# Centred products for every norm, layer-norm scale folded into the weights, and q and k rotated before they are normalised

### Which function is being tuned?

```python
def _layernorm(x, eps=1e-05):
    return (x - mean(x)) / sqrt(var(x) + eps)

h = _layernorm(x) * (1 + ca) + sa
x_in, z = split(h @ W_in.T);  x_in, z = tanh(x_in), sigmoid(z)
dt = sigmoid((x_in @ W_x.T)[..., :1] * W_dt + b_dt);  a = exp(-softplus(dt))
y = scan(h_t = a_t * h_{t-1} + (1 - a_t) * x_t)
x = x + ga * (_layernorm(y * z) * gamma + beta + h)
x0 = x
x = _layernorm(x) * (1 + cb) + sb
for l in range(2):                       # _layer
    q, k, v = split(shift_token(x) @ wqkv[l])          # 8 heads of 64
    q = l2norm(q) * q_scale[l];  k = l2norm(k) * k_scale[l]
    q = q * cos * scale + rotate_half(q) * sin * scale
    k = k * cos / scale + rotate_half(k) * sin / scale
    x = x + local_attention(8 * q, k, v) @ wo[l]       # windows of 64
    h = shift_token(x)
    h = _layernorm(h) * ln_g[l] + ln_b[l]
    a, g = split(h @ w1[l] + b1[l])
    x = x + (a * gelu(g)) @ w2[l] + b2[l]
out = x0 + gb * x
```

### What was edited?

The mean product now uses the identity less 1/128 (`centre`), so that PSUM holds the deviation itself; the subtractions are gone, squares and the following products read PSUM, and those products (`b_xn1`, `b_xn2`, `c_z`) run on VectorE. `w1` is multiplied by `ln_g` once for each layer (`w1_fold`), `ln_b @ w1` is added to `b1` once for each layer (`b1_mm`, `b1_set`), and the layer norm's own scale and offset step (`c_aff`) is gone. q and k are rotated straight from the projection's PSUM banks (`rot_u`, `rot_w`, all of them now on VectorE), added up on GpSimd or VectorE (`rot`), and multiplied by 1/norm last, q and k apart (`q_unit`, `k_unit`), on GpSimd 22 times and on VectorE 10 times. The buffer `qk_n` is gone; `qk_u` and `rn` are doubled. A projection's banks are free after `rot_w`. The lists of all four engines are new: TensorE has 11 idle products where it had 14, and GpSimd's lists begin as shown. On VectorE the list runs `b_xn2.0 b_hB.0 b_x1.1 w1_fold.0 b_a.2 b_w.2 b1_set.0 b_scan.2 b_g.2 rot_u1.0 rot_w1.0 rot_u0.0 rot_w0.0 b_a.3 qk_ss0.0` at the first unit.

```diff
...
     "gpsimd": """
-        b_xh.0 b_xn1.0 b_xh.1 b_xn1.1 b_xn1.2 b_xh.2 b_xh.3 rot_set.0 b_xn2.1 b_xn2.2 rot1.0 b_xn1.3 rot_w1.1
...
+        b_xh.0 b_xh.1 rot_set.0 b_xh.2 rot1.0 rot0.0 b_xh.3 k_unit1.0 k_unit0.0 q_unit1.0 q_unit0.0 rot0.1
...
-    "q_proj0": "qk_n0", "q_proj1": "qk_n1", "v_proj0": "v_sb0", "v_proj1": "v_sb1",
+    "q_proj0": "rot_w0", "q_proj1": "rot_w1", "v_proj0": "v_sb0", "v_proj1": "v_sb1",
...
+        centre = sb("centre", [128, 128])
...
+        b1f = sb("b1f", [128, DEPTH, 6])
...
-        rn = sb("rn", [128, TILES, 2 * HEADS])
+        rn = sb("rn", [128, 2, TILES, 2 * HEADS])
         nwt = sb("nwt", [128, TILES, 2 * HEADS])
-        qk_n = sb("qk_n", [128, TILES, 2 * INNER])
-        qk_u = sb("qk_u", [128, TILES, 2 * INNER])
+        qk_u = sb("qk_u", [128, 2, TILES, 2 * INNER])
...
             def b_mean(u, k):
                 take_bank(f"b_mean{k}", u)
-                pe.wait_ge(sig["consts_set"], 1)
+                pe.wait_ge(sig["centre_set"], 1)
                 pe.wait_ge(sig["b_g" if k == 1 else "b_x1"], u + 1)
                 src = scan_work(u)["gate"] if k == 1 else X1[:, cols(u)]
-                mm(seq(f"b_mean{k}", u), avg[:], src, start=True, stop=True).then_inc(sig[f"b_mean{k}"], 1)
+                mm(seq(f"b_mean{k}", u), centre[:], src, start=True, stop=True).then_inc(sig[f"b_mean{k}"], 1)
...
-                mm(seq("c_mean", u), avg[:], X[:, u % SEQS, 0:L], start=True, stop=True).then_inc(sig["c_mean"], 1)
+                mm(seq("c_mean", u), centre[:], X[:, u % SEQS, 0:L], start=True, stop=True).then_inc(sig["c_mean"], 1)
...
-                pe.wait_ge(sig["c_aff"], u + 1)
-                pe.wait_ge(sig["layer1_in" if u >= SEQS else "late_in"], 32 if u >= SEQS else 80)
+                pe.wait_ge(sig["c_xn"], u + 1)
+                pe.wait_ge(sig["w1_fold"], u // SEQS + 1)
...
+            def bias_product(l):
+                take_bank("b1_mm", l)
+                pe.wait_ge(sig["vec_in"], 32)
+                pe.wait_ge(sig["layer1_in" if l else "late_in"], 32 if l else 80)
+                for half in range(2):
+                    for k, (lo, m) in enumerate(CHUNKS):
+                        last = mm(ps[0:m, bank_of["b1_mm", l], 3 * half + k:3 * half + k + 1],
+                                  w1s[:, l, half * HID + lo:half * HID + lo + m], vec[:, V_LN_B + l:V_LN_B + l + 1],
+                                  start=True, stop=True)
+                last.then_inc(sig["b1_mm"], 1)
...
-                act.wait_ge(sig[f"b_dev{k}"], u + 1)
-                f(B["tanh" if k == 1 else "rstd"], B["a" if k == 1 else "dev"], ACT.Square, scale=0.25 if k == 1 else 1.0)\
+                act.wait_ge(sig[f"b_mean{k}"], u + 1)
+                f(B["tanh" if k == 1 else "rstd"], seq(f"b_mean{k}", u), ACT.Square, scale=0.25 if k == 1 else 1.0)\
...
-                act.wait_ge(sig["c_dev"], u + 1)
-                f(crstd[:, b, :], dev[:, b, :], ACT.Square).then_inc(sig["c_sq"], 1)
+                act.wait_ge(sig["c_mean"], u + 1)
+                f(crstd[:, b, :], seq("c_mean", u), ACT.Square).then_inc(sig["c_sq"], 1)
...
-            def b_deviation(u, k):
-                B = scan_work(u)
-                dve.wait_ge(sig[f"b_mean{k}"], u + 1)
-                dst, src = (B["a"], B["gate"]) if k == 1 else (B["dev"], X1[:, cols(u)])
-                v.tensor_tensor(dst, src, seq(f"b_mean{k}", u), ALU.subtract).then_inc(sig[f"b_dev{k}"], 1)
+            def centre_matrix(u):
+                dve.wait_ge(sig["ident_in"], 16)
+                v.tensor_scalar(centre[:], idf[:], 1.0 / D, None, ALU.subtract).then_inc(sig["centre_set"], 1)
+            def bias_folded(l):
+                dve.wait_ge(sig["b1_mm"], l + 1)
+                dve.wait_ge(sig["vec_in"], 32)
+                product, o, m = full("b1_mm", l)[:, 0:6].rearrange("p (j k) -> p j k", j=2), V_B1 + 6 * l, CHUNKS[2][1]
+                b1 = vec[:, o:o + 6].rearrange("p (j k) -> p j k", j=2)
+                out = b1f[:, l, :].rearrange("p (j k) -> p j k", j=2)
+                v.tensor_tensor(out[:, :, 0:2], product[:, :, 0:2], b1[:, :, 0:2], ALU.add)
+                v.tensor_tensor(out[0:m, :, 2:3], product[0:m, :, 2:3], b1[0:m, :, 2:3], ALU.add).then_inc(sig["b1_set"], 1)
+            def scale_folded(l):
+                dve.wait_ge(sig["b1_mm"], l + 1)
+                v.tensor_scalar(w1s[:, l, :], w1s[:, l, :], vec[:, V_LN_G + l:V_LN_G + l + 1], None, ALU.mult)\
+                    .then_inc(sig["w1_fold"], 1)
...
-                r = B["tanh" if k == 1 else "rstd"]
+                r = scan_work(u)["tanh" if k == 1 else "rstd"]
                 dve.wait_ge(sig[f"b_rstd{k}"], u + 1)
-                dve.wait_ge(sig[f"b_dev{k}"], u + 1)
-                v.tensor_tensor(r, B["a" if k == 1 else "dev"], r, ALU.mult).then_inc(sig[f"b_xn{k}"], 1)
+                v.tensor_tensor(r, seq(f"b_mean{k}", u), r, ALU.mult).then_inc(sig[f"b_xn{k}"], 1)
...
-            def normed(u, t):
-                dve.wait_ge(sig[f"qk_newton{t}"], 4 * u + 4)
-                if u >= 1:
-                    dve.wait_ge(sig[f"rot_u{t}"], u)
-                    dve.wait_ge(sig[f"rot_w{t}"], u)
-                v.tensor_tensor(heads(qk_n[:, t, :], 2 * HEADS), two(f"q_proj{t}", u).rearrange("p b (h d) -> p (b h) d", h=HEADS),
-                                rn[:, t, :].unsqueeze(2).broadcast_to([128, 2 * HEADS, DH]),
-                                ALU.mult).then_inc(sig[f"qk_n{t}"], 1)
...
             def rotate_cos(u, t):
-                dve.wait_ge(sig[f"qk_n{t}"], u + 1)
+                dve.wait_ge(sig[f"qk_sq{t}"], u + 1)
                 dve.wait_ge(sig["rot_set"], u // SEQS + 1)
-                if u >= 1:
-                    dve.wait_ge(sig[f"qT_mm{t}"], u)
-                    dve.wait_ge(sig[f"kT_mm{t}"], u)
-                v.tensor_tensor(both(qk_u[:, t, :]), both(qk_n[:, t, :]),
+                if u >= 2:
+                    dve.wait_ge(sig[f"qT_mm{t}"], u - 1)
+                    dve.wait_ge(sig[f"kT_mm{t}"], u - 1)
+                v.tensor_tensor(both(qk_u[:, u % 2, t, :]), two(f"q_proj{t}", u).rearrange("p j (h d) -> p j h d", h=HEADS),
                                 rot[:, u // SEQS, t, 0:2, :].unsqueeze(2).broadcast_to([128, 2, HEADS, DH]), ALU.mult)\
                     .then_inc(sig[f"rot_u{t}"], 1)
             def rotate_sin(u, t):
-                dve.wait_ge(sig[f"qk_n{t}"], u + 1)
+                dve.wait_ge(sig[f"qk_sq{t}"], u + 1)
                 dve.wait_ge(sig["rot_set"], u // SEQS + 1)
                 if u >= 1:
                     dve.wait_ge(sig[f"rot{t}"], u)
                 for half in range(2):
                     a, b = slice(32 * half, 32 * half + 32), slice(32 - 32 * half, 64 - 32 * half)
-                    last = v.tensor_tensor(both(qk_w[:, t, :])[:, :, :, a], both(qk_n[:, t, :])[:, :, :, b],
+                    last = v.tensor_tensor(both(qk_w[:, t, :])[:, :, :, a],
+                                           two(f"q_proj{t}", u).rearrange("p j (h d) -> p j h d", h=HEADS)[:, :, :, b],
                                            rot[:, u // SEQS, t, 2:4, a].unsqueeze(2).broadcast_to([128, 2, HEADS, 32]), ALU.mult)
                 last.then_inc(sig[f"rot_w{t}"], 1)
...
+            def normed(u, t, which):
+                dve.wait_ge(sig[f"rot{t}"], u + 1)
+                dve.wait_ge(sig[f"qk_newton{t}"], 4 * u + 4)
+                x = heads(qk_u[:, u % 2, t, INNER * which:INNER * which + INNER], HEADS)
+                r = rn[:, u % 2, t, HEADS * which:HEADS * which + HEADS].unsqueeze(2).broadcast_to([128, HEADS, DH])
+                v.tensor_tensor(x, x, r, ALU.mult).then_inc(sig[f"{'qk'[which]}_unit{t}"], 1)
...
-            def c_deviation(u):
+            def c_first(u):
                 b = u % SEQS
-                dve.wait_ge(sig["c_mean"], u + 1)
-                v.tensor_tensor(dev[:, b, :], X[:, b, 0:L], seq("c_mean", u), ALU.subtract).then_inc(sig["c_dev"], 1)
+                dve.wait_ge(sig["c_rstd"], u + 1)
+                v.tensor_tensor(dev[:, b, :], seq("c_mean", u), crstd[:, b, :], ALU.mult).then_inc(sig["c_z"], 1)
...
-            def c_affine(u):
-                b, l = u % SEQS, u // SEQS
-                dve.wait_ge(sig["c_xn"], u + 1)
-                v.tensor_scalar(crstd[:, b, :], crstd[:, b, :], vec[:, V_LN_G + l:V_LN_G + l + 1], vec[:, V_LN_B + l:V_LN_B + l + 1],
-                                ALU.mult, ALU.add).then_inc(sig["c_aff"], 1)
...
-            def b_normalised(u, k):
-                B = scan_work(u)
-                r = B["tanh" if k == 1 else "rstd"]
-                pool.wait_ge(sig[f"b_rstd{k}"], u + 1)
-                pool.wait_ge(sig[f"b_dev{k}"], u + 1)
-                g.tensor_tensor(r, B["a" if k == 1 else "dev"], r, ALU.mult).then_inc(sig[f"b_xn{k}"], 1)
...
-            def c_first(u):
-                b = u % SEQS
-                pool.wait_ge(sig["c_rstd"], u + 1)
```

(94 more changed lines are left out.)

133 lines of the change are left out of this document (43 added, 90 removed), and 3 rows, old and new, of the table FREED_BY.

### What did one profiled run look like?

One profiled execution on the slowest core, in us unless ns is written; L12 is line 12 of the kernel. 1 busy time (PEld: TensorE's weight loads), 2 busy tenths in 40 slices (PEclk: granted clock), 3 DMA queues, 4 the chain that ended last, 5 costly groups with the idle time before them and its releaser, 6 DMA issues.

```text
span 224.6 us, 5124 instructions; the slowest of 8 cores (220.8 to 224.6 us)
## 1 busy us (share of the span) xinstructions
PE 203.9 (91%) x1738; PEld 135.0 (60%) x1738; DVE 184.0 (82%) x370; ACT 172.0 (77%) x504; POOL 92.8 (41%) x73
## 2 busy tenths in 40 slices
PE   5796888957599999999999999999999999999992
PEld 5564545434267757655775576557756867776661
DVE  2648869998697888978999794999788996976784
ACT  4489978872847998499869897978788697987740
POOL 0010254516454134593563919941952676101100
PEclk9859999985659999999999999999999999999999
DMA  4999100220000020000200020011000200100001
...
## 3 DMA queue, kind: packets, MB, share of 16 engines
...
## 4 chain that ended last, share of the span: by engine, by line
PE 72%; DVE 9%; ACT 7%; issue 6%; DMA 2%; SPq 1%; DVEq 0%; ACTq 0%
PE ps L433 10%; PE ps L548 10%; PE ps L480 7%; PE ps L450 7%; PE ps L524 6%; PE ps L489 6%; PE ps L440 5%; PE ps L559 4%; PE ps L505 4%; PE ps L463 3%; DMA x_row<-in_x 2%; PE ps L509 2%; DVE ss L924 2%; PE ps L511 2%; PE ps L532 2%
## 5 line engine op out<-in xcount | busy, mean ns | idle before, releaser
L710 ACT ACTIVATE prob<-ps,nmax 128x128 f32<-128x128 f32 x128 | 45.1, 394 | 5.8 <-DVE nmax L965 5.8
L1154 POOL TENSOR_TENSOR qk_w<-qk_n,rot 128x512 f32<-128x512 f32 x20 | 31.1, 1580 | 21.2 <-DVE qk_n L950 21.0
L433 PE MATMUL ps<-wq,X 128*128 128x512 f32 x64 | 31.3, 626 | 3.5 <-DVE work L848 2.8
L710 ACT ACTIVATION_READ_ACCUMULATOR prob<-ps,nmax 128x1 f32 x128 | 29.9, 234 | 0.0
L1165 POOL TENSOR_TENSOR prob<-prob,lrec 128x1024 f32<-128x1024 f32 x8 | 18.8, 2349 | 21.5 <-DVE lrec L972 21.5
L548 PE MATMUL ps<-work,w1s 128*128 128x256 f32 (+1 forms) x96 | 24.1, 390 | 0.0
L965 DVE TENSOR_REDUCE nmax<-ps 128x8 f32<-128x1024 f32 x16 | 19.5, 1217 | 3.6 <-PE ps L480 3.6
L433 PEld LDWEIGHTS ps<-wq,X 128*128 128x128 f32 x64 | 12.2, 198 | 16.4 <-issue 10.7
L450 PE MATMUL ps<-idf,qk_u 128*128 128x128 f32 x128 | 19.4, 297 | 2.7 <-DVE qk_u L1009 1.8
L651 ACT ACTIVATE qk_sq<-ps 128x1024 f32<-128x1024 f32 x16 | 16.4, 1034 | 6.9 <-PE ps L433 6.8
L450 PEld LDWEIGHTS ps<-idf,qk_u 128*128 128x128 f32 x128 | 15.9, 152 | 8.4 <-issue 5.3
...
## 6 DMA issues: line engine op xcount, KB each, us to landing
...
wq<-in_wqkv SPq DMA_DIRECT2D x2, 768.0 KB, 10.1
w1s<-in_w SPq DMA_DIRECT2D x2, 341.0 KB, 11.1
...
wos<-in_wo SPq DMA_DIRECT2D x1, 512.0 KB, 10.1
...
```

Of the source, the lines that this page charges most:

```text
L433: last = mm(ps[:, bank_of[f"q_proj{t}", u] + j, :], X[:, u % SEQS, TILE * t:TILE * t + TILE], wq[:, u // SEQS, INNER * j:INNER * j + INNER ...
L710: last = f(prob[:, t, h, :], ps[:, bank_of[f"s_mm{t}", u] + h // 4, o], ACT.Exp, bias=nmax[:, t, h:h + 1], accum_out=lsum[:, t, h:h + 1])
L1154: last = g.tensor_tensor(both(qk_w[:, t, :])[:, :, :, a], both(qk_n[:, t, :])[:, :, :, b], rot[:, u // SEQS, t, 2:4, a].unsqueeze(2).broad ...
```

### How fast was the old version?

| | before |
|---|---|
| time, median of 3 runs (range) | 225.74 us (225.56 to 226.73) |
| profiled execution: its own time | 226.41 us |
| span of its slowest core (core 0) | 224.6 us |
| spans of all cores | 220.8 to 224.6 us |
| TensorE busy | 203.9 us (91%) |
| VectorE busy | 184.0 us (82%) |
| ScalarE busy | 172.0 us (77%) |
| GpSimd busy | 92.8 us (41%) |
| chain that ended last | PE 72%, DVE 9%, ACT 7%, issue 6% |

### What did the forecast say?

The prediction took TensorE as the bound, with time to come only from where it waits or runs slowly. 225.7 less 2 (norms before the first projection) less 2 (slow stretch) gave 221.7 us, between 215.5 and 227.5.

### Did it help?

Change in run time: -2.8%.

The kernel after takes 219.58 us (median of four runs, 219.24 to 220.1), the one before in the same runs 226.24 (225.56 to 226.9): a ratio of 0.9715, with a 95% interval of 0.9669 to 0.9762, or 6.7 us less. The profiled execution after took 220.1 us.

A forecast was written before the change was run, and what follows sets the result against it.

The forecast's parts named there:

- Nothing is to be gained from 110 to 140 us: 110 to 140 us: TensorE is busy 29.71 of 30 us, so work taken off other engines shortens nothing by itself.
- Two norms ahead of the first projection: Scan part before the first projection: deviation gone, product moved to VectorE, 2 x 0.75 us, with hand-offs about 2 us saved.
- From the projection to the transposes: First projection to q and k transposes: 1.18 us product leaves the chain, but rotation ends on GpSimd; net zero.
- the slow stretch of 50 to 70 us: TensorE at granted clock 0.63, about 10 us lost; 2 us expected back as attention starts earlier and waits less.
- The other way: GpSimd's sums and half products in series for 10.5 us, attention some 3 us later: 229 us; chance of slower 0.21.
- The tail: Last layer norms: they lose two steps, but TensorE is busy then, so nothing gained.

### Why the prediction had the direction and not the size

The prediction was 221.7 us, 4 less than before; measured were 219.58, 6.7 less. Most of the time comes from where it was looked for, but the term for it was far too small, and another fits by luck.

**The main cause.** Between the first projection and about 70 us TensorE depends on work of the other engines, above all on the path through ScalarE, VectorE and GpSimd on which q and k are normed and rotated. Before, it idled 7.3 of the 40 us from 30 to 70 us, 1.8 of them behind a rotated q and k and 2.8 behind a deviation that stood late in VectorE's list; after, 3.2, and neither wait is left. The change gets through that path sooner: VectorE reaches the first attention output at 71.57 us instead of 79.28 on the slowest cores (70.7 for 76.8 as medians of the cores), with 2.4 us less work from 30 us on (39.55 for 41.92) and 5.3 us less idling (2.0 for 7.4). From 50 to 70 us TensorE is busy 19.57 of 20 us at full clock, where it was 15.83 at a granted 0.63. Over the whole span, in the mean of the eight cores, TensorE idles 3.8 us less (16.4 for 20.2) and is busy 1.9 us less (200.5 for 202.3): together the 5.7 us by which the mean span is shorter.

**Which part brings it.** New lists for the old steps did not bring it where that was tried: old steps took 227.29 us (0.4% more than before) in lists that keep VectorE and GpSimd apart, and 254.24 in lists chosen without regard to conflicts of the two. That no better list of the old steps exists is not shown. Of the steps the rotation from PSUM is the one that a run shows to matter: with lists chosen alike, without regard to conflicts, the kernels that rotate from PSUM took 236.5 and 236.9 us, those that norm first 254.2 and 254.6, centred or not. There VectorE's sine product took 680 ns from PSUM and 1528 to 1736 from SBUF. The kernel before had lists that mostly avoid this (685 ns), so that its gain from the same steps may well be smaller, and the runs don't say how the 6.7 us divide. Centring was worth nothing there. Its subtractions, put back into the kernel after with their mean product, cost 8 to 9 us, and most of that seems to be one 5.33 us stall of VectorE's list ahead of a step of 0.42 us.

A VectorE instruction was held until a GpSimd instruction ended: a 16-column clip of 173 ns took 2.15 us and ended 0.02 us after the GpSimd sum that ran when it started. The Trainium skill, SBUF — State Buffer, "Who interferes with whom", says that VectorE and GpSimd share a pair of SBUF ports under an exclusive lock: whichever of the two issues first holds it for its whole instruction, and the other blocks. By the same section of the Trainium skill this concerns VectorE instructions with two SBUF inputs (against a GpSimd instruction that reads SBUF) or in a two-port mode, and not those with at most one SBUF input outside those modes. The traces agree in that the sine product with one input in PSUM kept 678 to 681 ns in every kernel that has it; the clip has one input and would have to be in a two-port mode, which no row shows.

**The steps of the prediction, one by one.**

- *Nothing is to be gained from 110 to 140 us, where TensorE is full.* Right: 29.71 of 30 before, 30.00 after.
- *Two norms ahead of the first projection: 2 us.* The projection starts 2.4 us sooner on the median core (30.3 to 27.9); on the slowest core after, whose rows of x came late, not at all. But nothing of it is left at the first transposes, where the median core is 0.7 us later than before: that the term has the right size is luck, as the gain measured at the end was won behind them. Of the reason given, a subtraction of 415 ns gone from each norm and a product moved to VectorE, only the first was tried: with the subtractions back the projection moved by 0.5 us. The rest belongs to the moved product or to the new order, which no run isolates.
- *From the projection to the transposes: nothing, as GpSimd ends the rotation late.* This way took 15.6 to 15.8 us on all cores before and 16.8 to 20.0 after, so some 3 us were lost on the median core. It was also read from a wrong row: the first transposes before were at 45.87 us and not at 49.81, which was the second batch behind a 1.78 us wait; after, they are at 47.49 on the slowest core, eight at once. What was missed is behind them: all of the early q and k come on with waits of 0.3 us at most, and scores start at 51.03 instead of 53.85.
- *2 us back from the slow stretch of 50 to 70 us.* This term failed. The prediction itself put the loss there at 10 us and gave back 2; from 0.7 us later at the first transposes the median core comes to 6.1 us sooner at the first attention output, so 6.8 us were won between. The reason for so little was that VectorE's sum would hardly fall. It fell by 5.2 us (184.0 to 178.8). That comes from work that the new lists give to GpSimd and that the prediction did not count: VectorE's sums of the rotation go from 10 to 4 and its products of the softmax with 1/sum from 8 to 4, 24.1 us down to 9.8. The steps around the rotation save VectorE nothing: 19.4 us of norms go, while sines, cosines and products with 1/norm add 24.7 (only 4 of the 16 cosine products were not on VectorE already).
- *The other way, GpSimd in series for 10.5 us, so that attention starts 3 us later.* The series did run for the first sequence, from 36.3 to 48.8 us on the slowest core, with 3.1 us in it of waiting for 1/norm; the four half products took 4.05 us (1.3 each had been estimated). But scores start 3.2 us sooner on the median core and not later.
- *The tail: nothing.* Right, and a little lost: TensorE is busy 14.19 of 15 us from 190 to 205 us, where it was full.

**What fell as an explanation.** That one long wait of TensorE was the cost: with it moved away the time stayed (ratio 0.9991) and other waits took its place. That the clock alone was: with the same entry moved and five idle products more on TensorE the granted clock stayed at its upper level, 2.4 GHz, from 40 to 60 us, the time stayed too (0.9979), and the clock fell to 0.66 in the next 10 us, so that half of the slow stretch was tested. Nor is a full clock enough: the rotation alone, in lists chosen without regard to conflicts, had a granted 1.00 from 50 to 70 us with TensorE busy 16.42 of 20, and took 236.5 us. The clock still has a price: before, the core with 0.63 from 50 to 70 us needed 194.3 us from its first projection to its end, the one with 0.91 there 190.4. That is a comparison of cores and not an experiment; by it, as an estimate, up to some 4 us of the slowest core's time may hang on the clock.

**What stays open.** How much of the 6.7 us belongs to the rotation, to the centring and to the order in the change's own lists. Its steps with another choice of lists took 236.9 us, 17 more, so each half would have to be tried in lists as good as those of the change; that wasn't done. Nor do the runs take the rotation apart: the norm leaves the chain, VectorE reads PSUM, and GpSimd is rid of 20 sine products, 31.1 us of its time before (1580 ns each, 678 on VectorE after), all at once.
